# Five early units in place of eight, and the order in which VectorE takes the first products

## The chip, the cores and the metric

One Trainium2 chip, the same program on 8 cores, each with its own two sequences of the batch and all weights. The time is the device time of the slowest core in microseconds; shown are single executions and their median.

## The reference, cut to what matters

`x` is (16, 256, 128). It is layer-normalised to `xn`; three things are added to `x`: a linear recurrence over the 256 time steps (a complex diagonal one, with input matrices B and output matrices C), a skip term, and a feed-forward layer with 64 experts of width 88 and a shared expert of width 176:

```python
rw = _route(x, gate_w, gate_bias)          # top 8 of 64 experts, normalised, times 2.5
expert_out = vmap(lambda g, u, d: silu(x @ g.T) * (x @ u.T) @ d.T)(Wg, Wu, Wd)
routed = einsum('eth,te->th', expert_out, rw)
shared = _mlp(x, Sg, Su, Sd)
```

The weight of an expert can be multiplied in anywhere between the up product and the down product: on `up`, or on `silu(gate) * up`.

## The kernel before, in words

A core holds 512 tokens as columns (`T` = 512); every tile is 128 partitions by 512. The hidden width is cut into `U` = 46 units: units 0 and 1 are the shared expert (88 rows each, `SC` = 2), units 2 to 45 the routed ones, four (`GU`) to a group of weights, 11 groups. A routed unit has two rows of every expert, so one transposed weight matrix `weight_T` (times 2.5) serves all units.

For each unit TensorE makes a gate and an up product into a PSUM bank each (`gate_and_up`, L885), each in three passes (L869 to L871: high part by high part, low by high, high by low, since both operands are split in two for precision). Later it makes the unit's down product (`down`, L895, issued at L904), which adds into the bank `p_y` over all units. There are three gate banks `p_g` and three up banks `p_u`; unit u takes number u modulo 3, so a unit waits for its bank to be free of unit u-3 (`wait_bank_free`, L296). The downs trail: `DOWN_TRAIL` says how many units behind (7 before unit 7, then 6, 5, 4), and their results of VectorE's product lie in a ring of 6 places, `hid`.

ScalarE takes the silu of the gate (L542). VectorE takes `up` times `weight_T` into `up_w` (L683, in `up`), and silu times `up_w` into `hid` (L699, in `product`). Both read one PSUM bank and so free it.

The routing weights are there late: VectorE computes them (L717 to L788) while TensorE already works, and TensorE turns them into the bank `p_s` (`weight_turn`, L875, L881) right behind the gate product of unit 7. So the first `EARLY` = 8 units are taken out of PSUM without weights: ScalarE writes the silu and a copy of up into SBUF (`early_silus`, `early_ups`; L542, L547, `up_out`), which frees both banks. Of these

- units 0 to 4 (`PRE` = 5) are multiplied, silu by up, on GpSimd (`pre_product`, L431, L436); for 2 to 4 VectorE then multiplies the weights in, from `p_s` times 2.5 (`weighted`, L686, L690), with the silu in SBUF as the one input and `p_s` as the other;
- units 5 to 7 go through VectorE alone: `up` as a scalar_tensor_tensor of the SBUF copy and `p_s` (L678), then `product` of the SBUF silu and the SBUF `up_w` (L699).

From unit 8 on, the silu stays in its PSUM bank. ScalarE makes `weight_T` out of `p_s` (`weight_out`, L588, L591) in its slot of unit 9, once VectorE has done its three early `up`s (`wait_ge(up_ready, EARLY - PRE)`).

Besides, GpSimd makes the low part of each block of weights (`block_lo`, L419) after ScalarE made the high part (`block_hi`, L519), and the low part of the recurrence's matrices (`lru_lo`, L424). TensorE makes the recurrence's input in `p_s` by two `drive` calls (L917) behind the downs of units 7 and 9 (`DRIVE_BEHIND`). The order on each engine is written out by hand: a loop over units, with `recurrence`, `between`, `head` and `slot_blocks` naming what goes into which unit's slot. The transfers of later weight groups are issued by SyncE when the down of a group's last unit is done (L361).

```python
early_silus = [hid[:, k, :] for k in range(RING)] + [spare[0], spare[2]]      # L188
for u in range(SC, PRE):                                                      # L823
    weighted(u)
for u in range(PRE, U):                                                       # L825
    up(u)
    ...
    product(u)
```

Of the kernel before, what the change touches and what calls it, by code (L numbers as in the profile page):

```python
# [19 lines left out]
ALU = mybir.AluOpType  # L20
# [16 lines left out]
ROUTED_SCALE = 2.5  # L37
# [18 lines left out]
def build(nc, x_tok, x_feat, small, shared_down, lru_mats, routed, out):  # L56
# [5 lines left out]
    GROUPS, _, KINDS, GU, _ = routed.shape  # L62
# [9 lines left out]
    UP_RING = 3  # L72
    EARLY = 8
    PRE = 5
    WARM_UP = 13
    LISTED = 8 + NG - TOP_GROUPS


    DOWN_TRAIL = ((7, 7), (9, 6), (11, 5), (U, 4))
    W_RING = 4  # L80
# [5 lines left out]
    with ctx:  # L86
# [69 lines left out]
        def part(k):  # L156
# [28 lines left out]

        spare = [lru[:, 2 + k, :] for k in range(4)] + [a[:, :, :].rearrange("p s d -> p (s d)")
                                                        for a in (x_in, x_norm)]
        early_silus = [hid[:, k, :] for k in range(RING)] + [spare[0], spare[2]]  # L188
        early_ups = [early_up[:, k, :] for k in range(RING)] + [spare[1], spare[5]]

# [89 lines left out]
        def wait_block_lo(eng, b):  # L280
            eng.wait_ge(w_lo_ready, BLOCK_ORDER.index(b) + 1)

        def wait_hid(eng, u):

            if u < SC:
                eng.wait_ge(pre_ready, u + 1)
            else:
                eng.wait_ge(hid_ready, u - SC + 1)

        def wait_up(eng, u):  # L290
            eng.wait_ge(up_ready, u - PRE + 1)

# [79 lines left out]
        def _(pool):  # L372
# [65 lines left out]
            for b in HEAD_BLOCKS[:4]:  # L438
                block_lo(b)
                if b == 1:  # L440
                    rates()
            for u in range(PRE):
                pre_product(u)
            powers()
            for b in HEAD_BLOCKS[4:]:
                block_lo(b)
            lru_lo()

# [50 lines left out]
            def state_lo_im():  # L499
# [4 lines left out]
                       40: state_lo_im}  # L504
            for u in range(EARLY - 1, U - GU):
                for b in slot_blocks(u):
                    block_lo(b)
                if u in between:
                    between[u]()

        @block.scalar
        def _(act):
# [75 lines left out]
            def weight_out():  # L588

                act.wait_ge(up_ready, EARLY - PRE)  # L590
                act.activation(weight_T[:, :], p_s[:, :], ACT.Copy, scale=ROUTED_SCALE).then_inc(weight_T_ready, 1)  # L591
# [8 lines left out]
            def state_hi_im():  # L600
                state_hi(1)

            recurrence = {9: weight_out, 11: angle, 13: turns, 14: whole_turns, 23: decay_table, 18: sine, 19: cosine,
                          20: drive_tables, 38: state_hi_re, 41: state_hi_im}
            DRIVE_OUT_SLOTS = [12, 14]

# [5 lines left out]
            for u in range(U):  # L612
                silu(u)
                if u < EARLY:
                    up_out(u)
                if u in DRIVE_OUT_SLOTS:
                    drive_out(DRIVE_OUT_SLOTS.index(u))
                for b in head.get(u, []) + slot_blocks(u):
                    block_hi(b)
                if u == 6:  # L620
                    lru_hi()
                if u in recurrence:
                    recurrence[u]()

        @block.vector
        def _(dve):
# [43 lines left out]
            def up(u):  # L670
                if u - UP_RING >= PRE:

                    wait_hid(dve, u - UP_RING)
                if u < EARLY:

                    dve.wait_ge(weight_turned, 1)
                    dve.wait_ge(early_ready, u + 1)
                    dve.scalar_tensor_tensor(up_w[:, u % UP_RING, :], early_ups[u], ROUTED_SCALE, p_s[:, :],  # L678
                                             ALU.mult, ALU.mult).then_inc(up_ready, 1)
                else:  # L680
                    dve.wait_ge(weight_T_ready, 1)
                    dve.wait_ge(u_ready, u + 1)
                    dve.tensor_tensor(up_w[:, u % UP_RING, :], banks[UP_BANK[u]][:, :], weight_T[:, :],  # L683
                                      ALU.mult).then_inc(up_ready, 1)

            def weighted(u):  # L686

                dve.wait_ge(weight_turned, 1)
                dve.wait_ge(pre_ready, u + 1)
                dve.scalar_tensor_tensor(hid_place(u), early_silus[u], ROUTED_SCALE, p_s[:, :],  # L690
                                         ALU.mult, ALU.mult).then_inc(hid_ready, 1)

            def product(u):
                gate = early_silus[u] if u < EARLY else banks[GATE_BANK[u]][:, :]
                wait_up(dve, u)
                dve.wait_ge(silu_ready, u + 1)
                if u >= EARLY:
                    wait_place_free(dve, u)
                dve.tensor_tensor(hid_place(u), gate, up_w[:, u % UP_RING, :], ALU.mult).then_inc(hid_ready, 1)  # L699

# [113 lines left out]
            def carry():  # L814
# [7 lines left out]
                          35: [(rotated, "h_re")], 39: [(rotated, "h_im")], 41: [(carry,)]}  # L822
            for u in range(SC, PRE):  # L823
                weighted(u)
            for u in range(PRE, U):  # L825
                up(u)
                for f, *k in recurrence.get(u, []):
                    f(*k)
                if u < U - 1:
                    product(u)  # L830
            last_product()

# [11 lines left out]
        def _(pe):  # L844
# [119 lines left out]

            DRIVE_BEHIND = [7, 9]

# [64 lines left out]
```

## Time and profile before

| what | value |
|---|---|
| median of 3 runs | 127.54 us (127.24 to 127.55) |
| the profiled execution | 127.0 us |
| its span on the slowest core (core 1) | 125.2 us |
| spans of the 8 cores | 121.5 to 125.2 us |
| busy on core 1 | PE 117.8, DVE 84.7, POOL 55.9, ACT 51.9 us |
| chain that ended last | PE 71%, issue 7%, DMA 6%, ACT 5%, DVE 4%, POOL 4% |

PE is TensorE, PEld its weight loads, DVE VectorE, ACT ScalarE, POOL GpSimd. A timeline row is start, duration, engine, line, operation, output and inputs, count; a bracket gives the idle time ahead of it and what ended it. PEclk is the granted TensorE clock as a share of 2.4 GHz. TensorE's matmul rows overlap: a three-pass product takes a new pass every 0.23 us at full clock although each row shows 0.40, and the first row of a group after a down can start before the down has left the array; the starts of the second and third pass are the steadier marks. The time of an execution is 1.8 us more than the span here (127.0 against 125.2).

### The profile page before, as it was taken

Reading aid. Unit: us, or ns where it says so; the run is one execution under the profiler, and the core shown is the slowest. Engines: PE = TensorE matmul, PEld = TensorE weight load, DVE = VectorE, ACT = ScalarE, POOL = GpSimd, SP = SyncE. Lnnn points to the kernel's source line nnn. Section 1 sums busy time; section 2 is a strip of 40 time slices with the busy share of each in tenths; the row PEclk is TensorE's granted clock in tenths of the full one; section 3 lists DMA queues with packets and bytes.
Section 4 is the critical chain, followed back from the end, with each engine's and each line's share of the span. In section 5 each row is a group of like instructions: output and inputs, shape, how many; then the busy total and the mean of one; then the engine's idle time right before and its main releaser. Section 6 shows DMA issues by size and latency. Waiting matters only on the chain.

```text
span 125.2 us, 1392 instructions; the slowest of 8 cores (121.5 to 125.2 us)
## 1 busy us (share of the span) xinstructions
PE 117.8 (94%) x424; PEld 77.3 (62%) x424; DVE 84.7 (68%) x163; ACT 51.9 (41%) x97; POOL 55.9 (45%) x62
## 2 busy tenths in 40 slices
PE   6999999997299999999999999999999999999991
PEld 2474787663265776766767667666676676766670
DVE  0756994899981446857567788996767748787522
ACT  4039999710340634363733623514424351421100
POOL 3427999999130210180299640474590650400000
PEclk9999999999756999999999999999999999999999
DMA  3999999200600034016034034000000000000002
GB/s 89 151 279 312 302 359 291 92 0 0 232 20 0 0 65 186 0 18 236 5 81 173 0 82 169 0 3 0 0 5 0 0 0 0 0 0 0 0 0 84
DMA packets 2842, 10.12 MB, mean 81 GB/s; under 512 B 315, under 2 KB 1043, under 8 KB 2835
## 3 DMA queue, kind: packets, MB, share of 16 engines
q1 hardware_dynamic: 2835, 10.04, 26.0%
q8 instruction: 3, 0.05, 0.1%
q14 instruction: 4, 0.03, 0.1%
HBM read 9.78 MB, written 0.26 MB: 80 GB/s over the span
## 4 chain that ended last, share of the span: by engine, by line
PE 71%; issue 7%; DMA 6%; ACT 5%; DVE 4%; POOL 4%; SPq 1%; DVEq 0%; POOLq 0%
PE p_y L904 27%; PE p_u L871 7%; PE p_u L870 7%; PE p_u L869 7%; DMA raw_w<-routed 6%; PE p_g L869 6%; PE p_g L871 5%; PE p_g L870 5%; POOL hid L436 4%; PE p_s L871 2%; PE p_s L870 2%; PE p_s L869 2%; ACT w_hi L519 2%; DVE up_w L678 2%; ACT hid L542 1%
## 5 line engine op out<-in xcount | busy, mean ns | idle before, releaser
L683 DVE TENSOR_TENSOR up_w<-p_u,weight_T 128x512 f32<-128x512 f32 x38 | 26.2, 689 | 25.2 <-PE p_u L871 25.2
L419 POOL TENSOR_TENSOR w_lo<-raw_w,w_hi 128x512 fp32r<-128x512 f32 x22 | 28.6, 1310 | 26.9 <-ACT w_hi L519 26.9
L904 PE MATMUL p_y<-hid,raw_w 128*128 128x512 f32 x80 | 40.5, 592 | 0.0
L542 ACT ACTIVATE p_g<-p_g 128x512 f32<-128x512 f32 x31 | 18.1, 582 | 42.2 <-PE p_g L871 42.2
L869 PE MATMUL p_g<-x_hi,w_hi 128*128 128x512 f32 x37 | 26.3, 710 | 3.2 <-DVE hid L699 3.1
L699 DVE TENSOR_TENSOR hid<-p_g,up_w 128x512 f32<-128x512 f32 x30 | 20.6, 687 | 0.8
L869 PE MATMUL p_u<-x_hi,w_hi 128*128 128x512 f32 x44 | 17.8, 405 | 0.3 <-POOL w_lo L419 0.3
L871 PE MATMUL p_u<-x_lo,w_hi 128*128 128x512 f32 x44 | 17.7, 402 | 0.0
L904 PEld LDWEIGHTS p_y<-hid,raw_w 128*128 128x128 f32 x80 | 14.9, 188 | 4.4 <-issue 1.0
L870 PE MATMUL p_u<-x_hi,w_lo 128*128 128x512 f32 x44 | 17.6, 399 | 0.0
L871 PE MATMUL p_g<-x_lo,w_hi 128*128 128x512 f32 x37 | 14.8, 399 | 0.0
L870 PE MATMUL p_g<-x_hi,w_lo 128*128 128x512 f32 x37 | 14.7, 398 | 0.0
L519 ACT CAST w_hi<-raw_w 128x512 fp32r<-128x512 f32 x22 | 13.7, 624 | 2.0 <-DMA raw_w<-routed 2.0
L869 PEld LDWEIGHTS p_g<-x_hi,w_hi 128*128 128x128 f32 x37 | 7.1, 191 | 11.6 <-issue 6.5
L870 PEld LDWEIGHTS p_g<-x_hi,w_lo 128*128 128x128 f32 x37 | 7.2, 193 | 7.0 <-issue 6.7
L869 PEld LDWEIGHTS p_u<-x_hi,w_hi 128*128 128x128 f32 x44 | 8.4, 191 | 2.5 <-POOL w_lo L419 0.7
L871 PEld LDWEIGHTS p_u<-x_lo,w_hi 128*128 128x128 f32 x44 | 8.4, 190 | 2.1
L870 PEld LDWEIGHTS p_u<-x_hi,w_lo 128*128 128x128 f32 x44 | 8.4, 191 | 1.8
L542 ACT ACTIVATE p_s<-p_s 128x512 f32<-128x512 f32 x7 | 4.1, 582 | 10.5 <-PE p_s L871 10.5
L871 PEld LDWEIGHTS p_g<-x_lo,w_hi 128*128 128x128 f32 x37 | 7.1, 191 | 1.6
L849 PE MATMUL p_y<-zeros 128*128 128x512 bf16 x14 | 5.4, 556 | 1.2 <-DVE zeros L627 1.2
L436 POOL TENSOR_TENSOR hid<-hid,early_up 128x512 f32<-128x512 f32 (+1 forms) x5 | 6.3, 1281 | 0.0
(167 smaller groups left out, 137.7 us busy)
## 6 DMA issues: line engine op xcount, KB each, us to landing
raw_w<-routed SPq DMA_DIRECT2D x10, 768.0 KB, 6.8
raw_w<-routed SPq DMA_DIRECT2D x1, 512.0 KB, 7.3
x_in<-x_tok SPq DMA_DIRECT2D x2, 128.0 KB, 2.8
raw_w<-routed SPq DMA_DIRECT2D x1, 256.0 KB, 9.1
raw_lru<-lru_mats SPq DMA_DIRECT2D x1, 256.0 KB, 9.0
x_res<-x_feat SPq DMA_DIRECT2D x1, 256.0 KB, 13.2
y_feat<-early_up SPq DMA_DIRECT2D x2, 128.0 KB, 1.8
small_in<-small SPq DMA_DIRECT2D x1, 242.0 KB, 4.7
```

The lines of the kernel that those rows point to most:

```text
L419: pool.tensor_tensor(block_part(b, 1), raw_block(b), block_part(b, 0).bitcast(F32), ALU.subtract).then_inc(w_lo_ready, 1)
L436: pool.tensor_tensor(place, place, early_ups[u][0:rows(u), :], ALU.mult).then_inc(pre_ready, 1)
L519: act.copy(block_part(b, 0), raw_block(b)).then_inc(w_hi_ready, 1)
L542: act.activation(early_silus[u][0:rows(u), :] if u < EARLY else gate, gate, ACT.Silu).then_inc(silu_ready, 1)
L678: dve.scalar_tensor_tensor(up_w[:, u % UP_RING, :], early_ups[u], ROUTED_SCALE, p_s[:, :], ALU.mult, ALU.mult).then_inc(up_ready, 1)
L683: dve.tensor_tensor(up_w[:, u % UP_RING, :], banks[UP_BANK[u]][:, :], weight_T[:, :], ALU.mult).then_inc(up_ready, 1)
L699: dve.tensor_tensor(hid_place(u), gate, up_w[:, u % UP_RING, :], ALU.mult).then_inc(hid_ready, 1)
L849: pe.matmul(p_y[:, :], zeros[:, 0:P], zeros[:, :], start=True, stop=True)
L869: pe.matmul(out_, w_hi, m_hi, start=start, stop=False)
L870: pe.matmul(out_, w_lo, m_hi, start=False, stop=False)
L871: return pe.matmul(out_, w_hi, m_lo, start=False, stop=stop)
L904: pe.matmul(p_y[:, :], full_down(u), hid_place(u), start=first, stop=last).then_inc(y_done, 1)
```

## The change

Only five units are early; units 5, 6 and 7 keep their gate and up in PSUM and go the way of all later units. ScalarE makes `weight_T` directly behind TensorE's transposes, in its slot of unit 6. VectorE waits for that, takes `up` and `product` of unit 5 first, and then one `weighted` behind each of the products of 5, 6 and 7, so the order in which `hid` gets ready is 5, 2, 6, 3, 7, 4, 8, ... GpSimd's product of unit 4 moves behind two blocks of low parts, down 4 and both drives and the high part of the recurrence's matrices move by one unit or two.

```diff
--- before.py
+++ after.py
@@ -70,13 +70,12 @@
     BANKS = 3
     RING = 6
     UP_RING = 3
-    EARLY = 8
-    PRE = 5
+    EARLY = 5
     WARM_UP = 13
     LISTED = 8 + NG - TOP_GROUPS
 
 
-    DOWN_TRAIL = ((7, 7), (9, 6), (11, 5), (U, 4))
+    DOWN_TRAIL = ((7, 7), (10, 6), (11, 5), (U, 4))
     W_RING = 4
     RAW_RING = 6
     HALF_T = T // 2
@@ -183,10 +182,8 @@
 
 
 
-        spare = [lru[:, 2 + k, :] for k in range(4)] + [a[:, :, :].rearrange("p s d -> p (s d)")
-                                                        for a in (x_in, x_norm)]
-        early_silus = [hid[:, k, :] for k in range(RING)] + [spare[0], spare[2]]
-        early_ups = [early_up[:, k, :] for k in range(RING)] + [spare[1], spare[5]]
+        early_silus = [hid[:, k, :] for k in range(EARLY)]
+        early_ups = [early_up[:, k, :] for k in range(EARLY)]
 
 
         x_loaded = [sem(f"x_loaded{h}") for h in range(2)]
@@ -280,15 +277,17 @@
         def wait_block_lo(eng, b):
             eng.wait_ge(w_lo_ready, BLOCK_ORDER.index(b) + 1)
 
+        HID_ORDER = [5, 2, 6, 3, 7, 4] + list(range(8, U))
+
         def wait_hid(eng, u):
 
             if u < SC:
                 eng.wait_ge(pre_ready, u + 1)
             else:
-                eng.wait_ge(hid_ready, u - SC + 1)
+                eng.wait_ge(hid_ready, HID_ORDER.index(u) + 1)
 
         def wait_up(eng, u):
-            eng.wait_ge(up_ready, u - PRE + 1)
+            eng.wait_ge(up_ready, u - EARLY + 1)
 
         def wait_place_free(eng, u):
             eng.wait_ge(y_done, u - RING + 1)
@@ -439,11 +438,12 @@
                 block_lo(b)
                 if b == 1:
                     rates()
-            for u in range(PRE):
+            for u in range(EARLY - 1):
                 pre_product(u)
-            powers()
             for b in HEAD_BLOCKS[4:]:
                 block_lo(b)
+            pre_product(EARLY - 1)
+            powers()
             lru_lo()
 
             def clamp():
@@ -502,7 +502,7 @@
             between = {9: gamma, 15: clamp, 18: re_cos, 20: im_sin, 22: im_cos, 23: re_sin,
                        29: out_re_cos, 31: out_im_sin, 33: out_re_sin, 35: out_im_cos, 37: state_lo_re,
                        40: state_lo_im}
-            for u in range(EARLY - 1, U - GU):
+            for u in range(EARLY, U - GU):
                 for b in slot_blocks(u):
                     block_lo(b)
                 if u in between:
@@ -587,7 +587,7 @@
 
             def weight_out():
 
-                act.wait_ge(up_ready, EARLY - PRE)
+                act.wait_ge(weight_turned, 1)
                 act.activation(weight_T[:, :], p_s[:, :], ACT.Copy, scale=ROUTED_SCALE).then_inc(weight_T_ready, 1)
 
             def state_hi(k):
@@ -600,9 +600,9 @@
             def state_hi_im():
                 state_hi(1)
 
-            recurrence = {9: weight_out, 11: angle, 13: turns, 14: whole_turns, 23: decay_table, 18: sine, 19: cosine,
+            recurrence = {6: weight_out, 11: angle, 13: turns, 14: whole_turns, 23: decay_table, 18: sine, 19: cosine,
                           20: drive_tables, 38: state_hi_re, 41: state_hi_im}
-            DRIVE_OUT_SLOTS = [12, 14]
+            DRIVE_OUT_SLOTS = [11, 13]
 
             def lru_hi():
                 act.wait_ge(lru_loaded, 16)
@@ -617,7 +617,7 @@
                     drive_out(DRIVE_OUT_SLOTS.index(u))
                 for b in head.get(u, []) + slot_blocks(u):
                     block_hi(b)
-                if u == 6:
+                if u == 8:
                     lru_hi()
                 if u in recurrence:
                     recurrence[u]()
@@ -668,35 +668,28 @@
                                   ALU.subtract).then_inc(x_lo_ready, 1)
 
             def up(u):
-                if u - UP_RING >= PRE:
+                if u - UP_RING >= EARLY:
 
                     wait_hid(dve, u - UP_RING)
-                if u < EARLY:
-
-                    dve.wait_ge(weight_turned, 1)
-                    dve.wait_ge(early_ready, u + 1)
-                    dve.scalar_tensor_tensor(up_w[:, u % UP_RING, :], early_ups[u], ROUTED_SCALE, p_s[:, :],
-                                             ALU.mult, ALU.mult).then_inc(up_ready, 1)
-                else:
-                    dve.wait_ge(weight_T_ready, 1)
-                    dve.wait_ge(u_ready, u + 1)
-                    dve.tensor_tensor(up_w[:, u % UP_RING, :], banks[UP_BANK[u]][:, :], weight_T[:, :],
-                                      ALU.mult).then_inc(up_ready, 1)
+                dve.wait_ge(weight_T_ready, 1)
+                dve.wait_ge(u_ready, u + 1)
+                dve.tensor_tensor(up_w[:, u % UP_RING, :], banks[UP_BANK[u]][:, :], weight_T[:, :],
+                                  ALU.mult).then_inc(up_ready, 1)
 
             def weighted(u):
 
-                dve.wait_ge(weight_turned, 1)
+                dve.wait_ge(weight_T_ready, 1)
                 dve.wait_ge(pre_ready, u + 1)
                 dve.scalar_tensor_tensor(hid_place(u), early_silus[u], ROUTED_SCALE, p_s[:, :],
                                          ALU.mult, ALU.mult).then_inc(hid_ready, 1)
 
             def product(u):
-                gate = early_silus[u] if u < EARLY else banks[GATE_BANK[u]][:, :]
                 wait_up(dve, u)
                 dve.wait_ge(silu_ready, u + 1)
-                if u >= EARLY:
+                if u >= RING:
                     wait_place_free(dve, u)
-                dve.tensor_tensor(hid_place(u), gate, up_w[:, u % UP_RING, :], ALU.mult).then_inc(hid_ready, 1)
+                dve.tensor_tensor(hid_place(u), banks[GATE_BANK[u]][:, :], up_w[:, u % UP_RING, :],
+                                  ALU.mult).then_inc(hid_ready, 1)
 
             def last_product():
                 u = U - 1
@@ -820,14 +813,14 @@
                           24: [(rotated, "in_re")], 26: [(rotated, "in_im")],
                           27: [(scan, 0, 0), (scan, 0, 1)], 28: [(scan, 1, 0)], 29: [(scan, 1, 1)],
                           35: [(rotated, "h_re")], 39: [(rotated, "h_im")], 41: [(carry,)]}
-            for u in range(SC, PRE):
-                weighted(u)
-            for u in range(PRE, U):
+            for u in range(EARLY, U):
                 up(u)
                 for f, *k in recurrence.get(u, []):
                     f(*k)
                 if u < U - 1:
                     product(u)
+                if u - EARLY + SC < EARLY:
+                    weighted(u - EARLY + SC)
             last_product()
 
 
@@ -962,7 +955,7 @@
                         (g_ready, u_ready)[kind], 1)
 
 
-            DRIVE_BEHIND = [7, 9]
+            DRIVE_BEHIND = [6, 8]
 
             first_gate_and_up()
             for u in range(1, U):
```

## Rows read from the trace of the kernel before

**Rows 1.** The page of core 1: busy tenths and granted clock in 40 slices

```profile
PE   6999999997299999999999999999999999999991
PEclk9999999999756999999999999999999999999999
```

**Rows 2.** Spans and mean granted clock of the cores

```profile
core 1: 125.2 us, clock 0.971
core 5: 121.5 us, clock 1.000
...
die 0 (median of its cores): 123.7 us, clock 0.985
```

**Rows 3.** Core 1 by stretches: us, busy PE, PEld, DVE, ACT, POOL, granted clock, DMA

```profile
34.00:36.00 2.00, 2.00 (x6) 1.52 (x6) 1.93 (x4) 0.79 (x2) 0.00 (x0) 0.50 0.30 123
...
45.00:80.00 35.00, 35.00 (x127) 23.60 (x127) 24.57 (x37) 15.45 (x30) 13.99 (x12) 1.00 0.27 91
```

**Rows 4.** Timeline of core 1, TensorE, 19 to 41 us

```profile
19.83 0.60 PE L881 MATMUL p_s<-ident,weight 128*128 128x128 f32 x4
...
20.96 1.88 PE L904 MATMUL p_y<-hid,raw_sdown 88*128 88x512 f32 x4
...
22.92 0.39 PE L870 MATMUL p_g<-x_hi,w_lo 128*128 128x512 f32 x1
...
25.17 0.39 PE L870 MATMUL p_g<-x_hi,w_lo 128*128 128x512 f32 x1
...
29.45 1.02 PE L904 MATMUL p_y<-hid,raw_w 128*128 128x512 f32 x2
...
33.53 0.79 PE L869 MATMUL p_g<-x_hi,w_hi 128*128 128x512 f32 x1 [3.06 <-DVE hid L699]
...
40.32 0.40 PE L869 MATMUL p_g<-x_hi,w_hi 128*128 128x512 f32 x1
```

**Rows 5.** Timeline of core 1, VectorE, 22 to 34 us

```profile
22.95 0.69 DVE L690 SCALAR_TENSOR_TENSOR hid<-hid,p_s 128x512 f32<-128x512 f32 x1 [0.55 <-POOL hid L436]
23.56 0.68 DVE L678 SCALAR_TENSOR_TENSOR up_w<-early_up,p_s 128x512 f32<-128x512 f32 x1
24.27 4.78 DVE L699 TENSOR_TENSOR hid<-hid,up_w 128x512 f32<-128x512 f32 x1
28.97 0.67 DVE L678 SCALAR_TENSOR_TENSOR up_w<-lru,p_s 128x512 f32<-128x512 f32 x1
...
32.06 0.69 DVE L683 TENSOR_TENSOR up_w<-p_u,weight_T 128x512 f32<-128x512 f32 x1
32.78 0.69 DVE L699 TENSOR_TENSOR hid<-p_g,up_w 128x512 f32<-128x512 f32 x1
33.39 0.68 DVE L683 TENSOR_TENSOR up_w<-p_u,weight_T 128x512 f32<-128x512 f32 x1
```

**Rows 6.** Timeline of core 1, GpSimd, 16 to 31 us

```profile
16.59 6.26 POOL L436 TENSOR_TENSOR hid<-hid,early_up 88x512 f32<-88x512 f32 x5
...
23.51 2.53 POOL L419 TENSOR_TENSOR w_lo<-raw_w,w_hi 128x512 fp32r<-128x512 f32 x2
...
27.23 2.95 POOL L419 TENSOR_TENSOR w_lo<-raw_w,w_hi 128x512 fp32r<-128x512 f32 x2
```

**Rows 7.** Timeline of core 1, ScalarE

```profile
20.00 0.66 ACT L542 ACTIVATE lru<-p_g 128x512 f32<-128x512 f32 x1
...
31.37 0.60 ACT L591 ACTIVATE weight_T<-p_s 128x512 f32<-128x512 f32 x1 [4.96 <-DVE up_w L678]
```

**Rows 8.** Timeline of core 5, TensorE, 32 to 37 us

```profile
32.65 0.50 PE L869 MATMUL p_g<-x_hi,w_hi 128*128 128x512 f32 x1 [3.03 <-DVE hid L699]
...
36.56 0.40 PE L869 MATMUL p_g<-x_hi,w_hi 128*128 128x512 f32 x1
```

**Rows 9.** Timeline of core 1, VectorE and GpSimd, 53 to 56 us

```profile
53.19 2.54 POOL L419 TENSOR_TENSOR w_lo<-raw_w,w_hi 128x512 fp32r<-128x512 f32 x2
...
54.68 0.69 DVE L699 TENSOR_TENSOR hid<-p_g,up_w 128x512 f32<-128x512 f32 x1
```

## The prediction

> **What bounds the kernel now.** I read the page's slices first. TensorE is at nine tenths or more in nearly every slice but one near 30 us, where it falls to 2, and in the three slices behind it the granted clock reads 7, 5 and 6 tenths [rows 1]. So TensorE's own work sets the time, except at one place that costs twice: a stop, and then the lower clock level (0.50 of 2.4 GHz, so 1.2 GHz) with the engine fully busy again [rows 3]. From 45 to 80 us TensorE has no idle time at all while VectorE, ScalarE and GpSimd have plenty [rows 3]; nothing there can be gained or lost by moving work between those three.
>
> The stop is the gate product of unit 11, which waited 3.06 us for a product of VectorE, the one that frees the gate bank of unit 8 [rows 4]. Why VectorE was late is in its own rows: the product of unit 5, with both inputs in SBUF, shows 4.78 us where its neighbours show 0.69 [rows 5]. In that time GpSimd runs one multiply or subtract after another: 23.51 to 26.04, the recurrence's low part, then 27.23 to 30.18 [rows 6]. The product ended at 29.05, some 4.1 us late, and units 6, 7 and 8 queue behind it. Products with the gate in PSUM are not held: at 54.68 one took 0.69 in the middle of GpSimd's 53.19 to 55.73 [rows 9].
>
> **What the lower clock costs.** From the start of unit 11's gate to that of unit 12 core 5, whose mean clock is 1.000, needs 36.56 - 32.65 = 3.91 us [rows 2, 8]. Core 1 needs 40.32 - 33.53 = 6.79 for the same work [rows 4], so the clock costs it 2.88. Behind that point both need the same: 125.2 - 40.32 = 84.9 and 121.5 - 36.56 = 84.9 [rows 2, 4, 8]. Core 5 had the same stop of 3.03 us and kept its clock, so the fall is not certain behind such a stop, but the slowest core had it.
>
> **The change, from the transposes on (core 1).** Up to there nothing on TensorE's path moves: the transposes follow the gate of unit 7 at 19.83 and are done at 20.43 [rows 4].
>
> 1. weight_T. ScalarE's silu of unit 6 began at 20.00 and took 0.66 [rows 7]; the copy of unit 5's up ahead of it falls away, so it begins some half a microsecond earlier (estimated, under the 0.66 of its neighbour) and is over by 20.2. So ScalarE is waiting when the transposes end. weight_T takes 0.60 [rows 7]: 20.47 to 21.07. Before, it was made at 31.37.
> 2. up(5), then product(5). The pair is spaced 0.72, and the next operation comes 0.61 behind the product [rows 5]. With 0.05 for the semaphore (product ends 33.47, gate starts 33.53 [rows 4, 5]) up(5) starts at 21.12, product(5) at 21.84, done 22.53, seen by TensorE at 22.59.
> 3. Gate of unit 8 now needs this; before, it needed only ScalarE's silu. Its second pass runs at 22.92 today, and on core 5 a gate that had been waiting had its second pass 0.33 behind its release (estimated from the first row of [rows 8], 0.50 long, less the 0.17 by which a pass overlaps). So a release at 22.59 makes 22.92: just in time. This is the tight place. Cost 0, bounded by 0 and, if weight_T takes the 0.66 of the SBUF silu at 20.00 [rows 7] and the semaphores twice 0.05, by 0.15. I take 0.1.
> 4. VectorE goes on: weighted(2) 22.45, up(6) 23.06 (a weighted is followed in 0.61, as 22.95 to 23.56 [rows 5]), product(6) 23.78 to 24.47, weighted(3) 24.39, up(7) 25.00, product(7) 25.72 to 26.41, weighted(4) 26.33 to 27.02, up(8) 26.94, product(8) 27.66 to 28.35. Three operations for 1.94 us, then two for 1.33, against 2.25 us of TensorE for a unit (22.92 to 25.17 [rows 4]): VectorE only gains from here.
> 5. TensorE's needs against these: down(2) at 24.08 has its input at 23.14. Gate of unit 9, second pass 25.17, needs a release at 24.84 and has it at 24.53. Down(3), which now stands alone before unit 10, is at 26.33 and has its input at 25.08; gate of unit 10 follows at 27.19 and has unit 7's bank at 26.47. Downs 4 and 5 run from 28.59 to 30.31 with inputs there by 27.02. Gate of unit 11 needs product(8) at 28.41 and comes at 30.31. That is the same work in front of unit 11 as before (downs 0 to 5), whose last down began at 29.45 and ended at 30.31. So the stop of 3.06 is gone, with 1.9 us to spare.
> 6. GpSimd: four products of 1.25 from 16.59 end at 21.6 [rows 6]; the two blocks of low parts, 2.53, end at 24.1, earlier than the 26.04 of before and well ahead of unit 10; product(4) ends at 25.4, 0.9 ahead of weighted(4). Then powers (0.7, the gap from 22.85 to 23.51) and the recurrence's low part (1.2, from 26.04 to 27.23) end at 27.4, and the next two blocks at 30, as before. ScalarE's high part of those matrices, now behind unit 8's silu, is done near 25.3, ahead of its use at 26.1. Cost 0, covered by 0.8.
> 7. Drives: the first, now behind down(6), comes at 32.6 and needs weight_T (21.1), weighted(4) (27.0) and the low part (27.4). The second, behind down(8), needs the first copied out at 33.9 and comes at 36.4. The number of passes is unchanged. Cost 0.
> 8. Ring of six places: product(6) needs down(0), done 21.8, against 23.78; products 7 to 10 need downs 1 to 4, done at 22.7, 24.9, 27.2 and 29.5, against starts of 25.7, 27.7, 28.99 and 30.3. Cost 0.
> 9. SyncE's transfer for the seventh group waits for down(5), which ends at 30.3 in both; later ones come earlier. Cost 0.
> 10. ScalarE drops three copies; VectorE's operations are as many as before. Neither is on the path but for what steps 1 to 5 name.
> 11. The clock. With no stop, TensorE is busy from 12 us to the end. All slices with a busy TensorE ahead of the stop and behind 40 us have the full clock [rows 1], so the 2.88 goes too.
>
> A rule of the Trainium skill speaks against step 2: its page VectorE: DVE Perf Modes (section on the TRN2 errata) charges VectorE 120 cycles per instruction for a source in PSUM and 58 for one in SBUF. By it up(5) and product(5) would take 0.13 us longer in all, an estimate from that page, and gate 8 would stop that much longer. This trace does not show such a difference: 0.68 with the SBUF copy of up and 0.69 with up in PSUM [rows 5].
>
> **Sum.** Against the profiled execution of 127.0: -3.06 -2.88 +0.1 = -5.84, so 121.2 (a span of 119.4). Core 5 as a check: 121.5 - 3.03 = 118.5, and the 0.9 between them is their start: unit 11 begins at 33.53 and 32.65 [rows 4, 8]. The median of the runs is 127.54, 0.5 above the profiled one; since what varies among cores is the clock behind the stop, and that goes, I keep 121.2 and put the half into the range.
>
> **Rivals.**
> - **A late release at gate 8** (or 9). If one more ScalarE or VectorE operation lies in front of product(5), or weight_T waits for a silu, TensorE stops for 0.5 to 1.5 us at unit 8. For it: no slack there at all. Against: each link is a row. It gives 121.7 to 122.7.
> - **The clock falls all the same**, without the stop or from a shorter one. For it: it fell after a stop on core 1. Against: it stays full through all busy slices. Price up to 2.88: up to 124.1.
> - **The hold was not one of operands but of any VectorE operation that meets GpSimd's row of work.** This is the slower side. Product(5) would be held from 21.84 until GpSimd's first gap, which by step 6 is at 29.9; gate 8 would start near 30.7 in place of 22.7, and since the work from gate 8 to gate 11 is 30.31 - 22.69 = 7.6 us, gate 11 would come at 38.3, 4.8 later than before, and the clock would fall too: 131.8. It decides from a hold of about 3.1 us on, since a stop of 3.06 with its clock is what there is today. Against it: the product of [rows 9], and the two early `up`s, which read one SBUF tile and `p_s` and took 0.68 and 0.67 at 23.56 and 28.97 [rows 5], inside GpSimd's work [rows 6]. The Trainium skill, SBUF — State Buffer, section Who interferes with whom, says that a VectorE instruction with two SBUF inputs contends with a GpSimd one that reads SBUF, and one with at most one SBUF input does not, outside the two-port modes. By that rule none of the new early operations can be held, and the trace agrees: 4.78 us with two such inputs, 0.69 with one [rows 5, 9].
> - **The change does not do what it says**: the wait only moves to gate 8 with about its old length, 127.
>
> **How the numbers follow.** 0.3%, 0.4 us, is about what a measurement can tell from no change. My forecast has 0.78, the late release 0.10, the clock 0.06, the moved wait 0.03, the hold 0.03. The forecast's own bounds are 120.8 (no wait at gate 8, and some of the 1.8 us around the span less) to 121.8 (the median's half microsecond on top). With the late release and a part of the clock rival the range is 120.7 to 122.8. Faster 0.95, same 0.02, slower 0.03.
>
> **What would show it.** Right: in the changed profile VectorE's product of unit 5 has 0.69 and starts 1.4 us behind the transposes; weight_T (L591 before) starts right behind them; TensorE has no idle row over 0.3 us from unit 8 on; the granted clock reads 9 in all slices from 30 to 42 us; the spans of the cores lie within about 1 us. Wrong: an idle row ahead of unit 8's gate released by VectorE or ScalarE, a VectorE row of over 1 us before unit 11, a slice with a clock under 9, or a wait of a drive for GpSimd's low part.

## The result and the profile after

The changed kernel takes 120.85 us (median of 4 runs, 120.68 to 121.1), the one before 127.39 beside it; the ratio is 0.952 with a 95% interval of 0.943 to 0.960. Forecast were 121.2 and a range of 120.7 to 122.8. The slowest core of the profiled execution is again core 1, with a span of 118.9 us in place of 125.2 [rows 2].

The page of core 1, busy tenths and granted clock, and the spans of the cores:

```profile
PE   6999999999999999999999999999999999999990
PEclk9999999999999999999999999999999999999999
```

```profile
core 1: 118.9 us, clock 1.000
...
core 5: 118.5 us, clock 1.000
...
die 0 (median of its cores): 118.3 us, clock 1.000
```

The hole near 30 us and the three low digits of the clock behind it [rows 1] are gone, and the cores, which lay 3.7 us apart, lie within 0.8. The timeline of core 1 from the transposes on, ScalarE and VectorE, shows steps 1, 2 and 4 of the prediction one by one:

```profile
20.39 0.60 ACT L591 ACTIVATE weight_T<-p_s 128x512 f32<-128x512 f32 x1 [0.29 <-PE p_s L874]
...
21.02 0.69 DVE L676 TENSOR_TENSOR up_w<-p_u,weight_T 128x512 f32<-128x512 f32 x1 [1.88 <-ACT weight_T L591]
...
21.75 0.69 DVE L691 TENSOR_TENSOR hid<-p_g,up_w 128x512 f32<-128x512 f32 x1
22.36 0.68 DVE L683 SCALAR_TENSOR_TENSOR hid<-hid,p_s 128x512 f32<-128x512 f32 x1
...
27.51 0.69 DVE L691 TENSOR_TENSOR hid<-p_g,up_w 128x512 f32<-128x512 f32 x1
```

weight_T waited 0.29 us for the transposes, so ScalarE was early. Product(5) took 0.69 where it took 4.78 [rows 5], and product(8), the one that TensorE had waited for, starts at 27.51 in place of 32.78. GpSimd was as busy as before in that stretch:

```profile
21.50 2.52 POOL L418 TENSOR_TENSOR w_lo<-raw_w,w_hi 128x512 fp32r<-128x512 f32 x2
...
23.98 1.28 POOL L435 TENSOR_TENSOR hid<-hid,early_up 128x512 f32<-128x512 f32 x1
```

TensorE on the same core: the transposes, the gate of unit 8 (first and second pass), the second pass of unit 11's gate, that of unit 12's.

```profile
19.75 0.60 PE L874 MATMUL p_s<-ident,weight 128*128 128x128 f32 x4
...
22.49 0.51 PE L862 MATMUL p_g<-x_hi,w_hi 128*128 128x512 f32 x1
22.84 0.40 PE L863 MATMUL p_g<-x_hi,w_lo 128*128 128x512 f32 x1
...
30.45 0.39 PE L863 MATMUL p_g<-x_hi,w_lo 128*128 128x512 f32 x1
...
34.25 0.39 PE L863 MATMUL p_g<-x_hi,w_lo 128*128 128x512 f32 x1
```

There is no bracket, so no wait, and none comes later. At unit 8 the second pass comes at 22.84, 0.08 earlier than before [rows 4], as everything on this core did; from the start of the transposes it is 3.09 us in both (22.84 - 19.75 and 22.92 - 19.83 [rows 4]). How near it was shows in the waits of the weight loads, which overlap the passes: four loads waited for VectorE's products, 0.5 us the longest, under work of the array (columns: total, times, longest).

```profile
PEld p_g L862 <- DVE hid L691: 1.3, 4, 0.5
```

The experiments ran on three chips (numbered 0 for e1 to e4, 12 for e1b, e3b, e4b and e5 to e8, 1 for e9), and in most executions these granted some or all cores, whatever the kernel, only 0.81 of the clock from about 15 us on (0.83 in the mean); so what is compared below is not the slowest core but the cores at full clock, and each number is their median span, with how many there were. **Full** is a mean clock of 0.996 or more; **fell** is 0.96 to 0.995, a core whose clock dropped for a few microseconds behind a stop. The last column, for the traced cores at full clock, is the span less the start of the transposes: the cores come to the transposes at 18.5 to 20.6 us, and what follows them scatters far less than the span.

| kernel | full: cores, median span (lowest to highest) | fell: cores, median span | behind the transposes, full |
|---|---|---|---|
| before | 14, 121.65 (121.3 to 122.0) | 68, 123.7 | 102.5 (1 core) |
| changed, first measurement | 32, 118.5 (117.8 to 119.3) | 0 | 99.1 to 99.2 (8) |
| changed again (e9, chip 1) | 36, 118.25 (117.3 to 119.3) | 0 | 99.1 to 99.3 (6) |
| e1, before with three waits on GpSimd | 16, 118.2 (117.7 to 119.7) | 0 | 99.1 to 99.2 (8) |
| e2, changed, gate 5 in SBUF | 2, 120.2 (120.1 to 120.3) | 6, 122.0 | no trace |
| e7, changed, gates 5 to 7 in SBUF | 7, 120.5 (119.9 to 120.9) | 5, 122.2 | 101.4 (2) |
| e8, before, gates 5 to 7 left in PSUM | 3, 120.6 (120.4 to 120.7) | 7, 122.2 | 101.6 (2) |
| e3, changed, weighted first | 10, 120.85 (120.0 to 121.2) | 22, 122.4 | 101.5 and 101.6 (2) |
| e4, before with filler in the stop | 16, 121.7 (120.6 to 123.1) | 0 | 102.5 (3), 103.5 (1) |
| e5, changed, weight_T a slot later | 10, 119.1 (118.7 to 119.5) | 0 | 99.8 (2) |

(The row of before holds all chips. Its median at full clock is 121.8 on chips 0 and 12 and 121.5 on chip 1, so a difference of 0.3 between spans of different chips says nothing.) At full clock the change is worth 121.65 - 118.25 = 3.4 us, 3.35 by the last column, and where the clock fell 123.7 - 118.25 = 5.45. The rows of TensorE say the same of the stop. On core 5 of before, which kept its clock, unit 11's gate has its second pass 14.00 us behind the start of the transposes:

```profile
18.98 0.60 PE L881 MATMUL p_s<-ident,weight 128*128 128x128 f32 x4
...
32.98 0.39 PE L870 MATMUL p_g<-x_hi,w_lo 128*128 128x512 f32 x1
```

On core 1 of the changed kernel it is 30.45 - 19.75 = 10.70, so the stop costs 3.30 there, where its bracket reads 3.03 [rows 8]. In e3 and e8 as well the second pass shows a loss about a quarter of a microsecond larger than the bracket.

The expectations name times of a whole execution. For the changed kernel 120.85 goes with a median core of 118.5, so a full core's span and 2.35 (an estimate from these two) can be held against them.

### The profile page after: what moved, and what is told of

It is laid out like the page before. It is cut to its first block, busy times and chain, and to the rows that moved or that the text cites. A ratio compares the mean times of both kernels' runs of the same rounds, so it can differ in the third digit from the quotient of the medians.

```text
span 118.9 us, 1389 instructions; the slowest of 8 cores (118.1 to 118.9 us)
## 1 busy us (share of the span) xinstructions
PE 114.7 (96%) x424; PEld 76.0 (64%) x424; DVE 80.1 (67%) x163; ACT 50.8 (43%) x94; POOL 55.1 (46%) x62
## 4 chain that ended last, share of the span: by engine, by line
PE 87%; DMA 6%; POOL 2%; SPq 1%; DVE 1%; ACT 1%; issue 0%; DVEq 0%
PE p_y L897 32%; PE p_u L862 9%; PE p_u L864 9%; PE p_u L863 9%; PE p_g L864 7%; PE p_g L863 7%; PE p_g L862 7%; DMA raw_w<-routed 6%; POOL w_lo L418 2%; PE p_s L864 2%; PE p_s L863 2%; PE p_s L862 2%; SPq L346 1%; DVE early_up L833 1%; ACT w_hi L519 1%; PE p_s L907 0%
## 5 line engine op out<-in xcount | busy, mean ns | idle before, releaser
L676 DVE TENSOR_TENSOR up_w<-p_u,weight_T 128x512 f32<-128x512 f32 x41 | 28.2, 688 | 26.0 <-PE p_u L864 24.2
L897 PE MATMUL p_y<-hid,raw_w 128*128 128x512 f32 x84 | 42.5, 592 | 0.0
L542 ACT ACTIVATE p_g<-p_g 128x512 f32<-128x512 f32 x34 | 19.9, 586 | 40.2 <-PE p_g L864 40.2
L691 DVE TENSOR_TENSOR hid<-p_g,up_w 128x512 f32<-128x512 f32 x33 | 22.7, 688 | 0.9
L897 PEld LDWEIGHTS p_y<-hid,raw_w 128*128 128x128 f32 x84 | 15.7, 188 | 4.6 <-issue 1.0
```

The costliest lines, as they stand in the source:

```text
L542: act.activation(early_silus[u][0:rows(u), :] if u < EARLY else gate, gate, ACT.Silu).then_inc(silu_ready, 1)
L691: dve.tensor_tensor(hid_place(u), banks[GATE_BANK[u]][:, :], up_w[:, u % UP_RING, :], ALU.mult).then_inc(hid_ready, 1)
L897: pe.matmul(p_y[:, :], full_down(u), hid_place(u), start=first, stop=last).then_inc(y_done, 1)
```

## The experiments

**e1: the hold taken away without the change.** (The hold is what makes product(5) take 4.78 us in place of 0.69.) GpSimd's next three operations each wait for a product of VectorE, those of units 5, 6 and 7. So GpSimd is idle while VectorE makes product(5), and products 6 and 7 meet one operation of GpSimd's with a gap behind it; the operands, the eight early units, the late weight_T and VectorE's order are those of before.

```diff
-            for b in HEAD_BLOCKS[4:]:
+            for k, b in enumerate(HEAD_BLOCKS[4:]):
+                pool.wait_ge(hid_ready, 4 + k)
                 block_lo(b)
+            pool.wait_ge(hid_ready, 6)
             lru_lo()
```

> The kernel before, with nothing changed but three waits on GpSimd: the low part of block 6 waits for VectorE's product of unit 5, that of block 7 for unit 6, that of the recurrence's matrices for unit 7. Theory (VectorE's two-SBUF-input product is held while GpSimd runs without a gap): product(5) shows 0.69 in place of 4.78, products 6 and 7 at most 2 us each; the product of unit 8 ends near 30.3, the stop ahead of unit 11 is under 0.5 us, the clock stays full, about 121.3. Rival (the gain came from fewer ScalarE copies, the earlier weight_T or the order on VectorE): no change, 127.4.

VectorE and GpSimd of core 2, one of the four at full clock:

```profile
23.46 0.69 DVE L701 TENSOR_TENSOR hid<-hid,up_w 128x512 f32<-128x512 f32 x1
24.07 0.68 DVE L680 SCALAR_TENSOR_TENSOR up_w<-lru,p_s 128x512 f32<-128x512 f32 x1
24.78 1.29 DVE L701 TENSOR_TENSOR lru<-lru,up_w 128x512 f32<-128x512 f32 x1
...
26.71 1.27 DVE L701 TENSOR_TENSOR lru<-lru,up_w 128x512 f32<-128x512 f32 x1
```

```profile
24.23 1.30 POOL L419 TENSOR_TENSOR w_lo<-raw_w,w_hi 128x512 fp32r<-128x512 f32 x1 [1.51 <-DVE hid L701]
26.15 1.27 POOL L419 TENSOR_TENSOR w_lo<-raw_w,w_hi 128x512 fp32r<-128x512 f32 x1 [0.63 <-DVE lru L701]
```

Product(5) meets an idle GpSimd and takes 0.69. Product(6) starts at 24.78 inside GpSimd's block, and ends 0.54 after it (26.07 against 25.53), so it is held to the end of that block and no longer; product(7) likewise. The stop is gone and the cores at full clock span 118.2: the whole gain, with none of the change's edits. With 2.35 on top that is 120.6, where 121.3 was expected. The second run of it said the same (10 cores, median 118.15):

> The three waits on GpSimd in the kernel before, again. In e1 the four cores at full clock spanned 117.8 to 118.2 with product(5) at 0.69. Theory: 118.2 again on cores at full clock, and if all are, 120.7 in all. Rival: 121.5 or more.

**e2 and e7: the hold put back into the changed kernel.** The silu of unit 5 (in e7 those of 5, 6 and 7) goes to SBUF, and nothing else moves.

```diff
-                act.activation(early_silus[u][0:rows(u), :] if u < EARLY else gate, gate, ACT.Silu).then_inc(
-                    silu_ready, 1)
+                place = early_silus[u][0:rows(u), :] if u < EARLY else silu_five if u == 5 else gate
+                act.activation(place, gate, ACT.Silu).then_inc(silu_ready, 1)
...
+                gate = silu_five if u == 5 else banks[GATE_BANK[u]][:, :]
```

> The changed kernel, with one thing undone: the silu of unit 5 goes to an SBUF tile and the product of unit 5 reads it there, so that it has two SBUF inputs again; order, counts and waits stay. Theory: the product, ready at 21.75 while GpSimd works without a gap until 29.6, is held 4.5 to 8 us; TensorE stops 4 to 8 us ahead of unit 8 and the clock may fall too: 124.7 to 131.6. Rival (place of the gate is of no matter, order and early weight_T made the gain): 0.69 and 120.9.

> The changed kernel with the silus of units 5, 6 and 7 all in SBUF, so that their three products have two SBUF inputs each; order, counts and waits stay. Theory (operands and GpSimd's gapless work make the hold): each of the three products is held until a boundary of GpSimd's, together 4 to 8 us late, a stop ahead of unit 8 of 2 or more and others behind, 123 to 129. Rival (order and early weight_T made the gain, hold was a chance of the old order): under 1 us, at most 121.9.

VectorE, GpSimd and TensorE of core 4 in e7:

```profile
21.29 2.83 DVE L694 TENSOR_TENSOR hid<-x_norm,up_w 128x512 f32<-128x512 f32 x1
...
25.35 0.69 DVE L694 TENSOR_TENSOR hid<-x_in,up_w 128x512 f32<-128x512 f32 x1
...
27.28 1.43 DVE L694 TENSOR_TENSOR hid<-lru,up_w 128x512 f32<-128x512 f32 x1
```

```profile
21.09 2.48 POOL L420 TENSOR_TENSOR w_lo<-raw_w,w_hi 128x512 fp32r<-128x512 f32 x2
23.54 1.74 POOL L437 TENSOR_TENSOR hid<-hid,early_up 128x512 f32<-128x512 f32 x1
...
26.87 1.29 POOL L425 TENSOR_TENSOR lru_w_lo<-raw_lru,lru_w_hi 128x512 fp32r<-128x512 f32 x1 [0.92 <-ACT lru_w_hi L611]
28.12 2.98 POOL L420 TENSOR_TENSOR w_lo<-raw_w,w_hi 128x512 fp32r<-128x512 f32 x2
```

```profile
24.17 0.50 PE L864 MATMUL p_g<-x_hi,w_hi 128*128 128x512 f32 x1 [1.86 <-DVE hid L694]
```

The hold is back and with it a stop ahead of unit 8, so the rival falls: the place of the gate decides. The size was missed: I expected product(5) to be held 4.5 to 8 us and the three together 4 to 8, and in e2 at least 124.7 in all, where 120.2 and 2.35 make 122.6; its row is 2.1 us long in e2 (core 2, at 0.83 of the clock) and 2.8 here, so it was held 1.4 and 2.1, and products 6 and 7 were held 0 and 0.7. Product(5) got in between GpSimd's blocks and its product of unit 4, which then shows 1.74 in place of 1.28. Before, it had missed three such boundaries and got in at the fourth (GpSimd's last two blocks took 2.95 in place of 2.53 [rows 6]). Product(7) got in at the first boundary, at the end of GpSimd's operation of 26.87 to 28.16, though more blocks stood right behind it. I had taken a hold to last until GpSimd is idle.

**e8: the operands alone.** In the kernel before the silus of units 5 to 7 stay in PSUM, so that their banks come free only behind the products; all else as before.

```diff
-                act.activation(early_silus[u][0:rows(u), :] if u < EARLY else gate, gate, ACT.Silu).then_inc(
+                act.activation(early_silus[u][0:rows(u), :] if u < PRE else gate, gate, ACT.Silu).then_inc(
...
-                gate = early_silus[u] if u < EARLY else banks[GATE_BANK[u]][:, :]
+                gate = banks[GATE_BANK[u]][:, :]
...
-            elif v < EARLY:
+            elif v < PRE:
                 eng.wait_ge(silu_ready, v + 1)
```

> The kernel before with one thing changed: the silus of units 5 to 7 stay in their PSUM bank, so the three products read one SBUF tile and one PSUM bank; eight early ups, late weight_T and the old order (weighted 2, 3, 4 first) stay. The bank is then free only behind the product. Theory: product(5) takes 0.69 at about 24.3 with GpSimd at work as before, the stop of 3.06 ahead of unit 11 goes, one of 2.4 comes ahead of unit 8: a core at full clock spans 120.9 (before 121.5 to 122.0, changed kernel 118.5). Rival (products at that place are held by GpSimd whatever they read): product(5) over 2 us, spans of 122 or more.

Core 2 of it, VectorE, GpSimd, TensorE:

```profile
23.54 0.69 DVE L699 TENSOR_TENSOR hid<-p_g,up_w 128x512 f32<-128x512 f32 x1
```

```profile
22.75 2.52 POOL L419 TENSOR_TENSOR w_lo<-raw_w,w_hi 128x512 fp32r<-128x512 f32 x2
```

```profile
24.28 0.51 PE L869 MATMUL p_g<-x_hi,w_hi 128*128 128x512 f32 x1 [2.17 <-DVE hid L699]
```

The product starts inside the same GpSimd work, at the place in the program where it took 4.78, and takes 0.69 with one input in PSUM. The stop of 3.06 at unit 11 becomes one of 2.17 at unit 8, and the span 120.6. The operands alone win 1.05 of the 3.4 us (0.9 by what follows the transposes).

**e3: the order alone undone.** Gates in PSUM and early weight_T as changed, but weighted(2), (3), (4) ahead of up(5), and GpSimd's product of unit 4 ahead of its blocks again.

```diff
-        HID_ORDER = [5, 2, 6, 3, 7, 4] + list(range(8, U))
+        HID_ORDER = list(range(2, U))
...
-            for u in range(EARLY - 1):
+            for u in range(EARLY):
                 pre_product(u)
+            powers()
             for b in HEAD_BLOCKS[4:]:
                 block_lo(b)
-            pre_product(EARLY - 1)
-            powers()
...
+            for u in range(SC, EARLY):
+                weighted(u)
             for u in range(EARLY, U):
                 up(u)
...
-                if u - EARLY + SC < EARLY:
-                    weighted(u - EARLY + SC)
```

> The changed kernel, with the order alone undone: weighted 2, 3, 4 ahead of up(5), and GpSimd's product of unit 4 back ahead of its two blocks. Gates of 5 to 7 stay in PSUM. Theory (no slack at gate 8, so VectorE's order matters): product(5) ends at 24.8 in place of 22.4, TensorE stops some 2.3 us ahead of unit 8: 123.2, and up to 2.9 more if the clock falls. Rival (only the hold mattered, the order gives nothing since unit 11 has 1.9 us to spare): 120.9.

> The order on VectorE undone as in e3, again, since there the clock stood at 0.83 on all cores from 15 us on. There the gate of unit 8 waited 1.29 us for product(5). Theory: at full clock the stop is 2.3 us, 123.2, up to 2.9 more where the clock falls. Rival: 120.9.

Core 4 of the second run, at full clock, TensorE:

```profile
23.68 0.50 PE L861 MATMUL p_g<-x_hi,w_hi 128*128 128x512 f32 x1 [2.20 <-DVE hid L690]
```

The stop is 2.20 us where 2.3 were expected, the span 120.85, so 2.6 above the changed kernel (2.4 by what follows the transposes). The spare time at unit 11 does not help unit 8.

**e4: the stop filled.** In the kernel before 14 bf16 products of zeros are added into the down bank ahead of unit 11's gate. They add nothing to the result.

```diff
+                if u == 11:
+                    for _ in range(14):
+                        pe.matmul(p_y[:, :], zeros[:, 0:P], zeros[:, :], start=False, stop=False)
                 gate_and_up(u)
```

> The kernel before, with 14 bf16 products of zeros added into the down bank ahead of unit 11's gate, about 3 us of work in the place of the stop. Theory (the loss is a stop of 3.06 and, separately, a clock loss of up to 2.9 that the stop sets off): unit 11's gate starts at the same time, granted clock 1.0 on all cores, 124.1 to 124.6, and spans of all cores near 122. Rival (the clock falls there for another reason): clock falls as before, 127.4.

> The kernel before with 14 products of zeros in the place of the stop, again at full clock. Theory: gate of unit 11 at the same time, clock 1.0 on all cores, 124.1 to 124.6. Rival: clock falls as before, 127.4.

Core 6 of the second run, TensorE (one of the 14 records is missing), and its clock in the stretch behind the stop:

```profile
29.57 2.97 PE L971 MATMUL p_y<-zeros 128*128 128x512 bf16 x13
32.56 0.50 PE L869 MATMUL p_g<-x_hi,w_hi 128*128 128x512 f32 x1
```

```profile
34.00:36.00 2.00, 2.00 (x6) 0.96 (x6) 1.93 (x4) 1.06 (x3) 1.27 (x1) 1.00 0.00 0
```

The gate starts no earlier, and none of 16 cores lost its clock, where 68 of 82 did before. The span is 121.7, that of a core of before that kept its clock (the one core with 103.5 in the table had product(5) held for 6.06 us and so a second, shorter stop). So of the 5.45 us, 3.4 are the stop and 2.05 (123.7 - 121.65, up to 4 on the worst core) the clock that it sets off. With 2.35 the 121.7 make 124.05, and 124.1 to 124.6 were expected. The slowest core cannot show that gain here: on the cores at 0.83 of the clock the filler outlasts the stop and costs 2.6 us (138.7 against 136.1).

**e5: the tight place doubled.** weight_T in ScalarE's slot of unit 7.

```diff
-            recurrence = {6: weight_out, 11: angle, 13: turns, 14: whole_turns, 23: decay_table, 18: sine, 19: cosine,
+            recurrence = {7: weight_out, 11: angle, 13: turns, 14: whole_turns, 23: decay_table, 18: sine, 19: cosine,
```

> The changed kernel with weight_T made in ScalarE's slot of unit 7 in place of 6, so behind the silu of unit 7 and the high part of a block. It starts some 0.8 us later. Theory (gate 8 has no slack at full clock): a stop of 0.7 us ahead of unit 8, product 6 then also on the edge, 121.6. Rival (there is slack of a microsecond somewhere in that chain): 120.9.

TensorE and ScalarE of core 6:

```profile
19.30 0.60 PE L874 MATMUL p_s<-ident,weight 128*128 128x128 f32 x4
...
22.68 0.50 PE L862 MATMUL p_g<-x_hi,w_hi 128*128 128x512 f32 x1 [0.37 <-DVE hid L691]
23.02 0.39 PE L863 MATMUL p_g<-x_hi,w_lo 128*128 128x512 f32 x1
```

```profile
20.53 0.65 ACT L591 ACTIVATE weight_T<-p_s 128x512 f32<-128x512 f32 x1
```

The transposes end at 19.90 there, so weight_T starts 0.63 behind them in place of the 0.04 to 0.05 of a waiting ScalarE, and takes 0.65 in place of 0.60: it is done 0.64 later. The bracket reads 0.37, but the gate's second pass is 3.72 behind the start of the transposes in place of 3.09, so TensorE loses 0.63. What follows the transposes grows by the same (99.8 against 99.1 to 99.3); the spans by 0.6 against the first measurement and 0.85 against e9, on another chip. Expected were a 0.8 us later start and a stop of 0.7. The chain from weight_T to gate 8 has no slack that these rows can tell from none.

**e6: the small moves undone**, down 4, the drives and their copies one unit later; **e9: the changed kernel again.**

```diff
-    DOWN_TRAIL = ((7, 7), (10, 6), (11, 5), (U, 4))
+    DOWN_TRAIL = ((7, 7), (9, 6), (11, 5), (U, 4))
...
-            DRIVE_OUT_SLOTS = [11, 13]
+            DRIVE_OUT_SLOTS = [12, 14]
...
-            DRIVE_BEHIND = [6, 8]
+            DRIVE_BEHIND = [7, 9]
```

> The changed kernel with the place of down 4, the drives and their copies back where they were (one unit later). Theory (they cost and give nothing): as the changed kernel, cores at full clock at 118.5 within 0.3. Rival (the earlier drives are a part of the gain, or down 4 one unit earlier stops TensorE): 0.5 or more slower.

> The changed kernel as it is, beside the experiments on this chip. Theory (e6's moves and e1's waits are worth the same as the whole change, since all three keep TensorE without a stop): cores at full clock 118.2 to 118.6, cores at 0.83 within 0.3 of the 135.0 of e6 and the 135.1 of e1. Rival (the drives' place is a part of the gain): cores at 0.83 at 134.5 or less.

No core of e6 had the full clock. At 0.83 its 32 cores have a median of 135.0 us, the 12 of the changed kernel 134.75 on another chip, and the 56 of e1 135.1. What follows the transposes decides it for that clock: 115.5 to 115.6 us on the eight traced cores of e6 and 115.5 and 115.6 on the two of e9. So there the moves cost and give nothing; at full clock no run shows it.

## Why the prediction was right, and by how much it missed

- **What bounds it, and the hold** (first part): shown. e1 takes the long hold away by gaps in GpSimd's work and gets 118.2, the whole gain; e8 takes it away by the operand; e7 puts it back. The rival by which any VectorE operation there is held falls with e8 and with the 0.69 of product(5). The prediction cites a rule for it from the Trainium skill, page SBUF — State Buffer, section Who interferes with whom. The rows agree with it in kind: 4.78, 2.83 and 1.29 us with two SBUF inputs, 0.69 with one.
- **Steps 1, 2 and 4**: weight_T at 20.39 (20.47 forecast), up(5) at 21.02 (21.12), product(5) at 21.75 (21.84), product(8) at 27.51 (27.66). Nearly all of the difference is that core 1 was 0.08 earlier throughout; only the last has another 0.07.
- **Step 3**, the release at gate 8, forecast as just in time with 0.1 taken: no wait showed. e5 shows that there is no slack: 0.64 us at weight_T are 0.63 at TensorE. So the late release was a real rival whose condition did not occur. The prediction names a second rule of the Trainium skill, page VectorE: DVE Perf Modes, section on the TRN2 errata, which charges more for a PSUM source and by which this pair would have been 0.13 us longer (an estimate from that page). The prediction's own rows could not test it, since the `up` of 0.68 with its copy in SBUF reads `p_s` in PSUM as well. The runs do: 0.69 with the gate in PSUM and 0.69 for product(6) of e7, which was not held and had both inputs in SBUF.
- **Steps 5 to 10**, costs of nothing: no wait of TensorE showed at any of them. For the moved drives e6 shows it at 0.83 of the clock; at full clock it is open.
- **Step 11 and the clock**: right. e4 shows that the stop sets the fall off. The price of 2.88 was that of the slowest core, by which the time goes; over 68 cores the median is 2.05.
- **The size**: the span was forecast at 119.4 and is 118.9. Unit 11's gate was forecast at 33.53 - 3.06 + 0.1 = 30.57, and its first pass was at 30.45 - 0.23 = 30.22: 0.1 is the wait that did not come, 0.08 the earlier start of the core, and the rest, 0.17, is that the idle time of 3.06 counts from a down's modelled end at 30.47 while the array could take a new pass from 30.31, the time that step 5 gave. From there to unit 12 it took 3.80 and not core 5's 3.91, since that core's gate had just been released. Behind it 118.9 - 34.02 = 84.88, as before. Together 0.46. The half microsecond that I allowed for the median did not come.
- **The slower rival's price** (131.8) rested on a hold that lasts until GpSimd is idle. e2 and e7 show that this was too long.

## What to carry to other kernels

A VectorE operation with two SBUF inputs that meets a gapless row of GpSimd work can take several times its own length; look for it in the timeline as one row that is far longer than its kind, and take it away by leaving one input in PSUM or by a gap in GpSimd's work. When a buffer is kept longer for that, its next user needs the result earlier, so the order in front of it has to change too: here the operand alone won 1.05 us and the rest of the change the other 2.35. Of that rest two parts were undone singly, and each costs by itself: the order 2.6 us, the early weight_T 0.6; they are not terms of one sum. Three waits on GpSimd (e1) won as much as all of it. A stop of TensorE is worth more than its length where the granted clock falls behind it: price both, from cores of the same execution that did and did not keep it.

## What was not expected

- A held product doesn't wait for GpSimd to be idle. It got in at the end of the operation that held it (1.29 us in e1, where GpSimd then waited, and 1.43 for product(7) of e7, where it did not), at the second boundary (e7, 2.83 us), or at the fourth (before, 4.78 us); on core 2 of before it took 6.03 us. Where GpSimd had more work behind it, its next operation shows some 0.45 us more. What decides at which boundary it gets in is open.
- A core lost its clock more often behind a longer stop: 68 of 82 cores behind a bracket of 3.06 us, 22 of 32 behind 2.2 us (e3), 7 of 10 behind 2.17 us (e8), 5 of 12 behind 1.86 us (e7), none of 10 behind 0.37 us (e5), and none of 16 where 3 us were filled with products of zeros (e4). The brackets are those of the traced cores. Three cautions: e2 had no trace at full clock and lost it on 6 of 8 cores; two further cores of e5, at a mean of 0.93, fit no class; and the stop of before lies at unit 11, the others at unit 8. The length alone does not decide it: in one execution of e8 two cores kept their clock behind 2.17 us and two lost it behind 2.19 and 2.20, and in e7 two kept it behind 1.82 and 1.86 and two lost it behind 1.83 and 1.85. What else does is open.
- At 0.83 of the clock the whole change is worth 1.35 us (136.1 to 134.75; 1.55 on chip 1 alone) in place of 3.4. A likely reason is that TensorE comes to the gate later there and hides more of VectorE's delay: the stop of e8 is 1.0 to 1.2 us on its cores at 0.83 and 2.2 on the others. For before and changed themselves no trace shows it.
